# The second normalization, its transposes and its first aggregation moved into the ticks of the first recurrent step

## What was changed

Phase B is no stage of its own any more. Three ticks (`BETWEEN = 3 / NG`, with no stages of their own) lie between phase A and the recurrence, and the stages of phase B become stages of the first recurrent step, with offsets from 6 (statistics) to 2 (copies out); the products of phase B run three groups ahead of the gate products. All phases of an engine are now written by one `sweep`. Phase B gets its own input buffer (`work[5]`; the attention's `Y_s` moves into a free part of `gT_all`) and the banks 6 and 7; the recurrence uses one bank each for transposes (4) and sums (5) in the first step, and two each afterwards.

```diff
+BETWEEN = 3 / NG
+def first(stage):
+    def only(g, q, l):
+        if l == 0:
+            stage(g, q % 2, 0)
+    return only
+def state_bank(t):
+    return 4 if t < NG else 4 + t % 2
+def sum_bank(t):
+    return 5 if t < NG else 6 + t % 2
...
-        Y_s = [work[k][:, :, :, :]... for k in (5, 6)]
+        Y_s = [sT[:, 12 * ROWS + k * GW * (P + 2):12 * ROWS + (k + 1) * GW * (P + 2)]... for k in range(2)]
+        hb_s = work[5]
...
 GpSimd
-            sweep((1, [(4, ln_pow(A_PH)), (3, normalize_x), (-3, add_attended)]), (1, [(4, ln_pow(B_PH))]))
+            sweep((1, [(4, ln_pow(A_PH)), (3, normalize_x), (-3, add_attended)]), (BETWEEN, []),
+                  (STEPS, [(0, h_minus_n), (0, deg_pow_in_second_step), (6, first(ln_pow(B_PH)))]), (1, [...]))
...
 VectorE
-                dve.tensor_copy(gT_all[:, g], ps[:, 1]).then_inc(b_gT, 1)
+                dve.tensor_copy(gT_all[:, g], ps[:, 7]).then_inc(b_gT, 1)
-                  (1, [(4, by_pairs(ln_stats(B_PH, ...))), (3, by_pairs(ln_shift(B_PH))), (1, keep_gT)]), ring=4)
-            sweep((STEPS, [(1, split_h), (0, candidate), (-1, new_state), (1, low_g), (-3, to_x)]),
+                  (STEPS, [(1, by_pairs(split_h)), (2, first(keep_gT)), (5, first(ln_shift(B_PH))), (0, by_pairs(candidate)),
+                           (-1, by_pairs(new_state)), (1, by_pairs(low_g)), (-3, by_pairs(to_x)),
+                           (6, first(ln_stats(B_PH, lambda g, b: dve.wait_ge(a_x1, g + 1))))]),
...
 ScalarE
-                  (1, [(1, lambda g, b, _: keep_T(g, b, 1)), (3, aggregated), (3, ln_apply(B_PH, h_s, free_h))]))
-            sweep((STEPS, [(1, high_h), (-2, keep_nat), (0, reset), (-3, keep_g), (1, high_g), (0, candidate_and_update)]),
+                  (STEPS, [(1, high_h), (-2, keep_nat), (2, first(keep_T_b)), (0, reset), (-3, keep_g), (1, high_g), (5, first(aggregated)),
+                           (5, first(ln_apply(B_PH, hb_s, free_h))), (0, candidate_and_update)]),
...
 TensorE
+            def b_trans(g, b, _):
+                pe.wait_ge(ln_h, NG + g + 1)
+                pe.wait_ge(a_hT, NG + g)
+                if g == 0:
+                    pe.wait_ge(a_Y, NG)
+                for j in range(GW):
+                    last = pe.transpose(ps[:, 6, j * P:(j + 1) * P], hb_s[:, b, j], ident[:, :])
+                last.then_inc(a_T, 1)
...
-                    last = pe.matmul(ps[:, 1, j * P:(j + 1) * P], h_s[:, b, j], edges[:, g, j], start=True, stop=True)
+                    last = pe.matmul(ps[:, 7, j * P:(j + 1) * P], hb_s[:, b, j], edges[:, g, j], start=True, stop=True)
...
-                if l == 0:
-                    pe.wait_ge(a_hT, 2 * NG)
-                    pe.wait_ge(b_gT, NG)
+                if t == 0:
+                    pe.wait_ge(a_hT, NG)
+                    pe.wait_ge(a_adjT, NG)
+                    pe.wait_ge(a_at, NG)
...
-                back(pe, c_gk, t - 1)
-                    last = pe.matmul(ps[:, 6 + b, j * P:(j + 1) * P], new_h[:, b, j], edges[:, g, j], start=True, stop=True)
+                if l == 0:
+                    back(pe, c_gk, t)
+                else:
+                    pe.wait_ge(c_gk, max(t - 1, NG))
+                    pe.wait_ge(a_hT, 2 * NG)
+                    pe.wait_ge(b_gT, NG)
+                    last = pe.matmul(ps[:, sum_bank(t), j * P:(j + 1) * P], new_h[:, b, j], edges[:, g, j], start=True, stop=True)
...
+                  (STEPS, [(0, by_pairs(gate_products)), (-2, by_pairs(c_agg)), (-2, by_pairs(last_trans)), (-1, by_pairs(step_trans)),
+                           (3, first(b_trans)), (3, first(b_agg))]),
```

More of the change, by code:

```diff
@@ L70, in sweep @@
                 if begin <= t < end:
-                    stage((t - begin) % n, t % ring, (t - begin) // n)
+                    stage((t - begin) % n, (t - begin) % ring, (t - begin) // n)
 def build(nc, x_in, adj_in, mask_in, w0_in, b0_in, a_in, ab_in, gw_in, wih_in, whh_in, bih_in, bhh_in,
@@ L232, in build @@
         gate_r, gate_z, pre_n, cand_n, diff, _, new_h = work
-        Y_s = [work[k][:, :, :, :].rearrange("p b j e -> p (b j e)")[:, 0:GW * (P + 2)]
-               .rearrange("p (j e) -> p j e", e=P + 2) for k in (5, 6)]
+        Y_s = [sT[:, 12 * ROWS + k * GW * (P + 2):12 * ROWS + (k + 1) * GW * (P + 2)].rearrange("p (j e) -> p j e", e=P + 2)
+               for k in range(2)]
+        hb_s = work[5]
         V = st.rearrange("p (b j c) -> p b j c", b=2, j=GW)
@@ L415, in pow_e @@
                 pool.tensor_tensor(rstd_e[:, b], ve_e[:, b], half[:, :], ALU.pow).then_inc(le_rstd, 1)
-            sweep((STEPS, [(0, h_minus_n), (0, deg_pow_in_second_step)]), (1, [(-4, add_b2), (2, ln_pow(D_PH)), (-7, once(pow_e)), (-15, once(lambda g: pow_e(1)))]))
+            sweep((1, [(4, ln_pow(A_PH)), (3, normalize_x), (-3, add_attended)]), (BETWEEN, []),
+                  (STEPS, [(0, h_minus_n), (0, deg_pow_in_second_step), (6, first(ln_pow(B_PH)))]), (1, [(-4, add_b2), (2, ln_pow(D_PH)), (-7, once(pow_e)), (-15, once(lambda g: pow_e(1)))]))
             pool.wait_ge(d_HT, NG)
@@ L717, in constant_rows @@
                                   along(ident[:, GW:2 * GW]), ALU.add).then_inc(e_c, 1)
-            sweep((STEPS, [(1, split_h), (0, candidate), (-1, new_state), (1, low_g), (-3, to_x)]),
-                  (1, [(-3, constant_rows), (2, ln_stats(D_PH, lambda g, b: dve.wait_ge(c_x2, g + 1))), (-5, relu_add), (0, add_self),
-                       (1, ln_shift(D_PH, True)), (-6, once(stats_e)), (-6, once(variance_e)), (-8, once(shift_e)), (-10, once(low_hT)), (-12, once(low_kq)),
-                       (-14, once(lambda g: stats_e(1))), (-14, once(lambda g: variance_e(1))), (-16, once(lambda g: shift_e(1)))]))
+            sweep((1, [(2, prepare), (4, by_pairs(ln_stats(A_PH, lambda g, b: dve.wait_ge(x_ld[b], (g - b) * 8 + 16)))),
+                            (-2, by_pairs(finish)), (3, by_pairs(ln_shift(A_PH))), (0, take_edges), (2, prepare_more)]), (BETWEEN, []),
+                  (STEPS, [(1, by_pairs(split_h)), (2, first(keep_gT)), (5, first(ln_shift(B_PH))), (0, by_pairs(candidate)),
+                           (-1, by_pairs(new_state)), (1, by_pairs(low_g)), (-3, by_pairs(to_x)),
+                           (6, first(ln_stats(B_PH, lambda g, b: dve.wait_ge(a_x1, g + 1))))]),
+                  (1, [(-3, by_pairs(constant_rows)), (2, by_pairs(ln_stats(D_PH, lambda g, b: dve.wait_ge(c_x2, g + 1)))),
+                       (-5, by_pairs(relu_add)), (0, by_pairs(add_self)),
+                       (1, by_pairs(ln_shift(D_PH, True))), (-6, once(stats_e)), (-6, once(variance_e)), (-8, once(shift_e)), (-10, once(low_hT)), (-12, once(low_kq)),
+                       (-14, once(lambda g: stats_e(1))), (-14, once(lambda g: variance_e(1))), (-16, once(lambda g: shift_e(1)))]), ring=4)
             def sums(u):
@@ L821, in prepare, with keep_T, keep_T_b @@
                     act.activation(G[:, 0, 512 * k:512 * k + 512], ps[:, 6 + k], ACT.Copy).then_inc(p_ahi, 1)
[L824 to L830, removed]
+            def keep_T(g, b):
+                act.wait_ge(a_T, g + 1)
+                back(act, a_proj, g - 1)
+                act.activation(flat(hT_s[:, b]), ps[:, 0], ACT.Relu).then_inc(a_hT, 1)
+            def keep_T_b(g, b, _):
+                act.wait_ge(a_T, NG + g + 1)
+                act.activation(hT_all[:, g], ps[:, 6], ACT.Copy).then_inc(a_hT, 1)
             def scale_attended(g, b, _):
@@ L866, in aggregated @@
                 back(act, b_g, g - 1)
-            sweep((1, [(2, prepare), (0, keep_adjT), (1, lambda g, b, _: keep_T(g, b, 0)), (-2, scale_attended), (0, exps)]),
-                  (1, [(1, lambda g, b, _: keep_T(g, b, 1)), (3, aggregated), (3, ln_apply(B_PH, h_s, free_h))]))
             def high_h(g, b, l):
@@ L915, in keep_nat @@
                     back(act, c_g, t - 1)
-                    act.activation(flat(new_h[:, b]), ps[:, 4 + b], ACT.Copy).then_inc(c_nat, 1)
+                    act.activation(flat(new_h[:, b]), ps[:, state_bank(t)], ACT.Copy).then_inc(c_nat, 1)
             def keep_g(g, b, l):
@@ L923, in keep_g @@
                 act.wait_ge(c_g, t + 1)
-                act.activation(gT_all[:, g], ps[:, 6 + b], ACT.Copy).then_inc(c_gk, 1)
+                act.activation(gT_all[:, g], ps[:, sum_bank(t)], ACT.Copy).then_inc(c_gk, 1)
             def keep_HT(g, b, _):
@@ L970, in high_kq @@
                 act.activation(kq_hi[b], ps[0:KQ, 5 - b], ACT.Identity, bias=ckq[0:KQ, 0:1]).then_inc(e_kqhi, 1)
-            sweep((STEPS, [(1, high_h), (-2, keep_nat), (0, reset), (-3, keep_g), (1, high_g), (0, candidate_and_update)]),
+            sweep((1, [(2, prepare), (0, keep_adjT), (1, lambda g, b, _: keep_T(g, b)), (-2, scale_attended), (0, exps)]), (BETWEEN, []),
+                  (STEPS, [(1, high_h), (-2, keep_nat), (2, first(keep_T_b)), (0, reset), (-3, keep_g), (1, high_g), (5, first(aggregated)),
+                           (5, first(ln_apply(B_PH, hb_s, free_h))), (0, candidate_and_update)]),
```

(27 more changed lines are left out.)

## What the kernel has to compute

```python
h = jnp.maximum(_layernorm(x, axis=-1), 0.0)
x = x + _L0_gnn_ref(h, adj, ...)
h = jnp.maximum(_layernorm(x, axis=-1), 0.0)          # the second normalization
x = x + _L1_gnn_ref(h, adj, nodemask, weight, w_ih, w_hh, b_ih, b_hh)

# _L1_gnn_ref
A = (adj != 0).astype(x.dtype)
h = x
for l in range(weight.shape[0]):                      # five steps
    m = jnp.einsum('bnd,de->bne', h, weight[l])
    agg = jnp.einsum('bij,bid->bjd', A, m)
    h = _gru_cell(agg, h, w_ih, w_hh, b_ih, b_hh)
return h * mask[..., None]
```

## The kernel as it stood

| | before |
|---|---|
| time, median of 3 runs | 952.92 us (950.14 to 953.38) |
| profiled execution, its time | 953.6 us |
| profiled execution, its span | 951.8 us |
| TensorE matmul, busy | 885.4 us (93%) |
| TensorE weight load, busy | 770.3 us (81%) |
| ScalarE, busy | 771.6 us (81%) |
| VectorE, busy | 741.0 us (78%) |
| GpSimd, busy | 681.2 us (72%) |

### Profiler output for the unedited kernel

How to read it: one execution, slowest core, us unless ns; L and a number is a source line. 1 busy time by engine, 2 the same in 40 slices (tenths; PEclk the granted TensorE clock), 3 DMA queues, 4 the chain that set the end, 5 groups by cost and what they waited for, 6 DMA issues and landing times.

```text
span 951.8 us, 18681 instructions
## 1 busy us (share of the span) xinstructions
PE 885.4 (93%) x5465; PEld 770.3 (81%) x5465; DVE 741.0 (78%) x2642; ACT 771.6 (81%) x1581; POOL 681.2 (72%) x624
## 2 busy tenths in 40 slices
PE   4887789999999999999999976879999999999997
PEld 3877668888888888888888866758888888888886
DVE  4676766666666666666669999988999999999885
ACT  1499987777777777777776657989999999999996
POOL 3599435656777656556557756679999999899896
PEclk9799999999999999999999988999999999999999
DMA  7241000000000000000000012110100111100100
GB/s 212 67 134 35 0 2 1 1 1 1 1 1 1 1 1 1 1 1 1 1 1 1 23 39 73 48 37 19 46 27 27 27 38 37 28 27 27 34 20 23
DMA packets 48138, 25.36 MB, mean 27 GB/s; under 512 B 2851, under 2 KB 47606, under 8 KB 48038
## 3 DMA queue, kind: packets, MB, share of 16 engines
q1 hardware_dynamic: 46768, 23.44, 8.7%
q10 hardware_dynamic: 1078, 0.53, 0.2%
q0 software_dynamic: 192, 0.20, 0.1%
HBM read 18.92 MB, written 4.19 MB: 24 GB/s over the span
## 4 chain that ended last, share of the span: by engine, by line
PE 45%; POOL 30%; issue 11%; DVE 8%; ACT 4%; DMA 1%; SPq 0%; DVEq 0%; POOLq 0%; ACTq 0%
POOL edges L430 12%; PE ps L1134 11%; PE ps L1136 11%; PE ps L1135 11%; PE ps L1187 6%; POOL gT_all L423 6%; POOL edges L423 6%; PE ps L1166 4%; POOL work L373 3%; DVE bn L460 2%; POOL rstd L365 2%; ACT work L803 1%; DMA hT_all<-in_L_gnn_fc_w 1%; DVE mv L466 1%; ACT hT_all L939 1%
## 5 line engine op out<-in xcount | busy, mean ns | idle before, releaser
L398 POOL TENSOR_TENSOR work<-hT_all,work 128x512 f32<-128x512 f32 x80 | 120.6, 1507 | 158.6 <-ACT work L904 158.6
L1134 PE MATMUL ps<-split,gru_w 128*128 128x512 f32 x480 | 195.0, 406 | 1.4 <-DVE split L612 1.4
L1136 PE MATMUL ps<-split,gru_w 128*128 128x512 f32 x480 | 188.0, 392 | 0.0
L1135 PE MATMUL ps<-split,gru_w 128*128 128x512 f32 x480 | 187.2, 390 | 0.0
L430 POOL TENSOR_TENSOR edges<-edges,small 128x512 f32<-128x512 f32 x128 | 139.2, 1088 | 0.0
L1279 PE MATMUL ps<-hT_all,edges 128*128 128x128 f32 x1024 | 135.5, 275 | 0.0
L402 POOL TENSOR_TENSOR work<-work 128x512 f32<-128x512 f32 x80 | 129.5, 1619 | 6.3
L1279 PEld LDWEIGHTS ps<-hT_all,edges 128*128 128x128 f32 x1024 | 125.6, 192 | 0.8
L635 DVE SCALAR_TENSOR_TENSOR work<-ps,gate_b,work 128x512 f32<-128x512 f32 x80 | 60.1, 751 | 73.0 <-ACT work L896 72.8
L612 DVE TENSOR_TENSOR split<-hT_all,split 128x512 fp32r<-128x512 f32 x80 | 72.6, 908 | 51.1 <-ACT split L879 51.1
L1136 PEld LDWEIGHTS ps<-split,gru_w 128*128 128x128 f32 x480 | 90.1, 188 | 20.4
(11 more groups left out here) (178 smaller groups left out, 2315.1 us busy)
## 6 DMA issues: line engine op xcount, KB each, us to landing
gT_all<-in_adj SPq DMA_DIRECT2D x32, 256.0 KB, 2.9
x_all<-in_x SPq DMA_DIRECT2D x16, 256.0 KB, 3.3
work<-in_adj SPq DMA_DIRECT2D x16, 256.0 KB, 2.8
out_x<-x_all SPq DMA_DIRECT2D x16, 256.0 KB, 2.3
gru_w<-split SPq DMA_DIRECT2D x64, 4.0 KB
gru_w<-gru_w SPq DMA_DIRECT2D x64, 4.0 KB
hT_all<-in_L_gnn_fp_w ACTq DMA_DIRECT2D x1, 512.0 KB, 8.8
hT_all<-in_L_gnn_fc_w SPq DMA_DIRECT2D x1, 512.0 KB, 9.9
```

Source lines behind the costliest of these rows:

```text
L398: pool.tensor_tensor(flat(diff[:, b]), hT_all[:, g], flat(cand_n[:, b]), ALU.subtract).then_inc(c_d, 1)
L1134: pe.matmul(ps[:, bank], hi, split[:, b, src], start=start, stop=False)
L1135: pe.matmul(ps[:, bank], lo, split[:, b, src], start=False, stop=False)
L1136: return pe.matmul(ps[:, bank], hi, split[:, b, src + 1], start=False, stop=stop)
```

## Forecast, written ahead of the run

TensorE, continuously busy in the recurrence, was taken to set the pace in merged ticks too. 27.7 us saved between the stages minus 18.5 us of added work gives 9.2 us: 952.9 becomes 943.7 us, between 938 and 951 us.

## On the chip

New time over old: 1.0501, so slower.

The changed kernel takes 1000.09 us (median of 6 runs, 998.27 to 1004.23) against 952.97 us (950.14 to 955.21); the ratio is 1.0501, 95% interval 1.0478 to 1.0524. It is slower by 47 us, where 943.7 us were forecast.

The account below looks back on a forecast made before the run.

Parts of the forecast that it names:

- The step that failed: Merged ticks: TensorE's 6.9 us against ScalarE's 6.3 us, so TensorE sets the pace; normalization fills ScalarE's wait for the candidate.
- The added work, 1.42 us a tick on TensorE: Phase B's loads moved into the recurrence: 13 ticks grow by 1.42 us each, 18.5 us paid on TensorE.
- The saved stretch, 27.7 us: Between the stages: first gate product needs group 0 alone, comes near 108 us instead of 135.75 us, 27.7 us saved.
- The named other side: Merged ticks: ScalarE paces 16 ticks of 7.7 us, costing 36 us against 27.7 saved; 961 us; slower had 0.07.
- The rival that the single banks make the loss: Follow-ups' rival, first recurrent step: single banks make aggregation and copy take turns; third buffer stays at 990 us or more.

## Looking back

### Why the prediction was wrong

The prediction was 943.7 us, 938 to 951, with 0.75 for faster; the kernel took 1000.1 us. Point by point:

- **The main cause of the loss.** In the merged ticks ScalarE normalizes the second layer's input into one of two buffers. The buffer comes free when TensorE's aggregation of the same tick ends, at the very end of TensorE's list, behind the transposes of the new recurrent state; and ScalarE's tanh, from which that state is made, stands in its list behind the normalization. State, transposes, aggregation, normalization, tanh and state again are a loop of 10.6 us at full clock, 11.1 us in the mean over ten ticks, where a tick of the kernel before took 5.46 us. A third buffer for the normalized input, with every list in the order of the change, took the kernel from 1000.1 to 948.45 us (ratio to the kernel before 0.9945, 0.9925 to 0.9964).
- **The step that failed.** The prediction compared 6.9 us of TensorE's work with 6.3 us of ScalarE's and let the larger set the tick; the normalization was to fill ScalarE's wait for the candidate. Those sums were about right: ScalarE was busy for 5.89 us of a tick of 10.59 us, and with the third buffer TensorE's tick took 6.87 us. But the larger sum is only the least that a tick can take; where engines wait for each other in a fixed order, a loop of waits can be longer. The normalization did not fill a wait, it brought its own, 4.71 us in that tick, and the tanh behind it started 4.2 us after its input was complete (203.22 against 198.98 us). The two buffers and the waits of the moved stages stood in the diff and were not followed.
- **The added work, 1.42 us a tick on TensorE.** Right for a tick in which TensorE has no wait: with the third buffer such a tick takes 6.87 us at full clock against 5.46 us. The last two ticks of the changed kernel with added products, in which ScalarE has no group left to normalize, take 6.84 and 6.75 us. Over 13 ticks the term was 18.5 us; with the third buffer the stretch from the first gate product to the state transposes of group 12 grew from 74.20 to 98.01 us, 23.8 us.
- **The saved stretch, 27.7 us.** The first gate product was put near 108 us and came at 114.92 us, 20.8 us saved; the wait for the buffer already ran in the ticks ahead of it (2.98 us for ScalarE at 109.58 us). With the third buffer it came at 107.69 us, as forecast.
- **What was left out even without the loop.** With the third buffer the time is 948.45 us, not 943.7 us: the 23.8 us are 5.3 us more than the 18.5 us of the sum. From the first gate product to the first state transposes it took 13.30 us against 8.65 us before. Of these 4.7 us the added work explains 1.4 us; the rest had no term. VectorE waits 1.55 us there for GpSimd's power, and TensorE 3.14 us for the first new state. The tick behind that wait took 9.58 us, 2.7 us more than 6.87 us, with TensorE busy throughout at a granted clock of 0.70; that had no term either. The other eleven ticks took 6.83 us in the mean. In the account of the span, 28.1 us saved and 23.8 us paid leave 4.3 us, and the spans of 951.8 and 947.6 us differ by 4.2 us.
- **The named other side** was that ScalarE's work would pace ticks of 7.7 us (961 us). The sign was that of the result, the mechanism was not: ScalarE was idle for 4.7 of the 10.6 us of a tick, and the kernel took 1000 us.
- **Which pieces the loop has** was tested one by one. With ScalarE's tanh and sigmoid of the current group ahead of the normalization the tick at full clock fell from 10.59 to 7.90 us (966.4 us). With VectorE's wait for GpSimd's power behind the new state it fell to 9.08 us (978.8 us). With TensorE's added products between its gate products and its transposes of the state, two ticks took 14.79 us (961.2 us).
- **A reading that fell on the way.** With the added products at the head of TensorE's tick nothing was won (999.7 us), where 947 us were expected: they met a wait of 2.00 us for the single PSUM bank that ScalarE empties late. The rival that the single banks make the loss is refuted for the order of the change, as they are all kept in the kernel with three buffers. In that other order the trace shows the wait for the bank; what a second bank would win there was not measured.

The Trainium skill says in "TensorE: Matmul & The Clock Gate", section "Architectural detail: the array is 16× 32×32, not 1× 128×128", that the queues of ScalarE and VectorE are strictly first in, first out. This case's trace agrees: the tanh lay ready for 4.2 us behind a normalization that waited, and with it ahead in the list the kernel took 33.7 us less.

### What to carry to other kernels

When a stage is merged into the ticks of another, adding up the busy time of each engine gives only the floor of the tick. Draw the loops as well: for each moved operation, write down which tick's result it waits for, what stands behind it in its list, and follow that to its own release; a loop that closes within one tick costs the sum of its pieces. A buffer more can break such a loop at the price of memory (here 2 KB of each partition for 52 us). A change of order has to be followed in the same way: here one new place of TensorE's products met another wait and won nothing, and the next won 38.9 us.

### What the runs showed of the hardware

The granted clock was lower in many of the ticks with stalls. In the changed kernel it was 0.85 in the mean from 144 to 200 us, with 13.2 us of idle TensorE, and 1.00 in the same stretch of the kernel with a third buffer for the normalized input. But three ticks of the changed kernel from 199.64 to 231.39 us have the same waits for the state, 1.91 us, and a clock of 1.00, so a stall of this size did not always lower it. Products of one tick of the changed kernel, first at the lower level, 1.2 GHz, then at 2.4 GHz:

```profile
155.32 0.63 PE L1161 MATMUL ps<-split,gru_w 128*128 128x512 f32 x1
155.75 0.63 PE L1162 MATMUL ps<-split,gru_w 128*128 128x512 f32 x1
...
157.95 0.39 PE L1162 MATMUL ps<-split,gru_w 128*128 128x512 f32 x1
158.18 0.39 PE L1160 MATMUL ps<-split,gru_w 128*128 128x512 f32 x1
...
159.99 0.39 PE L1162 MATMUL ps<-split,gru_w 128*128 128x512 f32 x1
```

They start 0.43 and 0.23 us apart. Ahead of the slow ones TensorE had waited 0.97 us for a copy and 1.91 us for the state. The cost is small beside the loop: ten ticks at 10.59 us, the length of the tick at full clock, would be 105.9 us instead of 111.1 us, so by this estimate about 5 us of the 47 us are the clock's. With the third buffer one tick still ran at 0.70, behind a wait of 3.14 us, and cost 2.7 us. With TensorE's added products at the head of its tick, six of the eight ticks from 158.69 to 240.93 us ran at a lower clock, for example 10.71 us at 0.84 against 9.07 us at 1.00.

In the Trainium skill, "TensorE: Matmul & The Clock Gate", section "Wait — 56ns, not 53.3ns?", products of 512 columns start 426.7 ns apart at the lower level and 215.7 ns at the upper one; the trace agrees at the lower level, with 0.43 us. At the upper level it has more: nine gaps from 157.95 to 159.99 us are 0.227 us each in the mean, with a weight load for each product, and here the measurement decides.
